# FFN inner sum on VectorE across partitions, and the last stage's inner activations on VectorE

**Profiler page.** How to read it: one execution, slowest core, us unless ns; L and a number is a source line. 1 busy time by engine, 2 the same in 40 slices (tenths; PEclk the granted TensorE clock), 3 DMA queues, 4 the chain that set the end, 5 groups by cost and what they waited for, 6 DMA issues and landing times.

```text
span 2664.4 us, 54649 instructions; the slowest of 8 cores (2651.8 to 2664.4 us)
## 1 busy us (share of the span) xinstructions
PE 2216.4 (83%) x21607; PEld 1362.6 (51%) x21866; DVE 1241.7 (47%) x2588; ACT 1491.7 (56%) x1929; POOL 497.6 (19%) x457
## 2 busy tenths in 40 slices
PE   4788788898899986788988999898987888988853
PEld 2355456566666654445554646464554444545421
DVE  3166666555555544432232332323222455766665
ACT  2232223222222222368888889787887878888720
POOL 0000000000000000010010000100000447678776
PEclk9999899999999998999999999999998989999975
DMA  9034343311111122200000000000003202212221
GB/s 292 32 80 111 86 107 84 82 56 56 56 56 56 40 87 82 70 19 8 17 23 6 22 6 18 11 18 9 8 6 106 72 25 89 87 62 84 86 81 48
DMA packets 62296, 156.12 MB, mean 59 GB/s; under 512 B 7969, under 2 KB 24353, under 8 KB 61538
## 3 DMA queue, kind: packets, MB, share of 16 engines
q1 hardware_dynamic: 59184, 143.68, 15.9%
q0 software_dynamic: 1024, 8.39, 2.4%
q10 hardware_dynamic: 1842, 0.54, 0.1%
HBM read 110.64 MB, written 58.72 MB: 64 GB/s over the span
## 4 chain that ended last, share of the span: by engine, by line
PE 62%; DVE 16%; ACT 7%; issue 6%; POOL 6%; DMA 2%; another core or an unknown queue 1%; ACTq 0%; POOLq 0%; DVEq 0%; SPq 0%
PE SB L1081 9%; PE F L1027 9%; PE AVB L1109 8%; PE AV L978 7%; PE SA L959 7%; PE F L1055 5%; ACT attB L1655 4%; DVE bnst L1157 3%; PE F L935 3%; POOL ff L826 3%; PE F L1067 3%; PE F L921 2%; PE F L1009 1%; PE F L879 1%; POOL ytB L832 1%
## 5 line engine op out<-in xcount | busy, mean ns | idle before, releaser
L1655 ACT ACTIVATE attB<-SB,negCB 128x1024 bf16<-128x1024 f32 (+3 forms) x1152 | 1153.3, 1045 | 232.1 <-PE SB L1081 180.0
L1109 PEld LDWEIGHTS AVB<-VB,attB 128*128 128x128 bf16 x8448 | 380.0, 98 | 212.1 <-issue 88.4
L1081 PE MATMUL SB<-Q,K 64*128 64x512 bf16 (+3 forms) x2304 | 434.9, 373 | 62.4 <-ACT attB L1655 61.4
L1109 PE MATMUL AVB<-VB,attB 128*128 128x65 bf16 x8448 | 455.1, 195 | 16.7 <-DVE ctxn L1468 12.2
L1617 ACT ACTIVATE attA<-SA,cst 128x256 bf16<-128x256 f32 x272 | 124.9, 467 | 343.6 <-PE SA L959 339.7
L1027 PE MATMUL F<-BT,wrB 128*128 128x512 bf16 x923 | 264.7, 384 | 23.1 <-DVE K L1407 6.8
L959 PE MATMUL SA<-qbA,XT 128*128 128x256 bf16 (+1 forms) x2176 | 276.0, 272 | 5.0 <-ACT attA L1617 4.9
L978 PE MATMUL AV<-Va,attA 128*128 128x512 bf16 x983 | 270.1, 397 | 4.7 <-issue 1.1
L1261 DVE TENSOR_TENSOR asum<-asum,attA 128x256 f32<-128x256 f32 (+1 forms) x256 | 106.7, 417 | 329.0 <-ACT attA L1617 326.0
L959 PEld LDWEIGHTS SA<-qbA,XT 128*128 128x128 bf16 x2176 | 210.5, 99 | 84.1 <-issue 11.3
L807 POOL TENSOR_SCALAR_AFFINE_SELECT attB<-attB 128x256 bf16<-128x256 bf16 x160 | 65.6, 410 | 767.9 <-ACT attB L1655 767.9
(11 more groups left out here) (167 smaller groups left out, 2518.8 us busy)
## 6 DMA issues: line engine op xcount, KB each, us to landing
xp<-x SPq DMA_DIRECT2D x64, 512.0 KB, 5.3
xs<-xp SPq DMA_DIRECT2D x32, 512.0 KB, 3.3
xtB<-xs SPq DMA_DIRECT2D x32, 512.0 KB, 8.0
out<-xtB SPq DMA_DIRECT2D x32, 512.0 KB, 3.5
b_scr<-lntA SPq DMA_DIRECT2D x32, 256.0 KB, 2.4
btin<-b_scr SPq DMA_DIRECT2D x32, 256.0 KB, 6.4
c_scr<-ctxT SPq DMA_DIRECT2D x64, 128.0 KB, 1.9
CTX<-c_scr SPq DMA_DIRECT2D x8, 1024.0 KB, 5.8
```

The costliest lines, as they stand in the source:

```text
L1081: mm = e.matmul(M.SB[g % 2][:, h, qo:512], M.K[p % NR][64 * h:64 * h + 64, kc * 128:(kc + 1) * 128], M.Q[p % NR][64 * h:64 * h + 64, q0 + ...
L1109: mm = e.matmul(M.AVB[:, h, 66 * t:66 * t + 65], M.attB[:, g % 3, h, t * 128:(t + 1) * 128], M.VB[p % NR][:, kc, h, 0:65], start=(n == 0 a ...
L1655: q.on(e.activation(M.attB[:, g % 3, :, qo:512], M.SB[g % 2][:, :, qo:512], AF.Exp, bias=M.negCB[:, 8 * p + i:8 * p + i + 1])).then_inc(P. ...
```

**Old kernel.**

| what | value |
|---|---|
| time, median of 3 (range) | 2668.73 us (2667.24 to 2920.74) |
| profiled execution, its own time | 2665.97 us |
| its span, slowest core | 2664.4 us (cores 2651.8 to 2664.4) |
| busy over the span | PE 83%, ACT 56%, DVE 47%, POOL 19% |
| 300 to 600 us, of 300.00 us | PE 260.98, DVE 177.42, POOL 10.46 |
| 800 to 1000 us, of 200.00 us | PE 178.67, DVE 100.96, POOL 1.69 |
| 2200 to 2400 us, of 200.00 us | PE 174.62, ACT 167.99, DVE 132.25, POOL 143.83 |
| 2500 to 2600 us, of 100.00 us | PE 64.97, DVE 65.66, POOL 76.81; granted clock 0.84 |
| chain of waits from 2200 us, POOL `ff` L826 | 13.7% |
| DVE add, 128x256 f32 (L1261) | 417 ns |
| DVE eviction into `g_aug` (L1344) | 456 ns |

**Computes.**

```python
x = x + attn_a(layernorm(x))          # one head of width 1024, causal
x = x + ffn(layernorm(x))
x = x + attn_b(layernorm(x))          # 16 heads of 64, causal; ends in its own layernorm
x = x + ffn(layernorm(x))             # the same FFN weights

def ffn(x, Win, bin_, W1, b1, W2, b2, Wout, bout):      # M = 64, INNER = 16
    s = einsum('btd,dm->btm', x, Win) + bin_
    h = relu(s[..., None] * W1 + b1)
    g = einsum('btmh,mh->btm', h, W2) + b2
    return einsum('btm,md->btd', g, Wout) + bout
```

**Patch.**

`Fstack` is gone, and `Fsum` on VectorE takes its place: one operation adds the two accumulators over all 128 partitions, a second adds the lower half of the partitions (`ff[64:128]`), the upper half and the constant straight into `g_aug`. `Fhid` on GpSimd is gone: phase B uses the phase A form of `Fmid`, all on VectorE, two terms at a time. No PSUM bank is used between `Fproj` and `Fout`. The scheduler's assumed durations follow.

```diff
 def ffn_pieces(ph, u):
     out += [one(0.0, "Fmid", ph, u, j) for j in range(0, 8, 2)]
-    out += [sliced(2, 0.45, "Fstack", ph, u)]
+    out += [one(0.0, "Fsum", ph, u)]
...
 class Stage:
     PE = {"op": 0.22, "Ftr": 0.13,
-          "Fproj": 0.23, "Fstack": 0.45, "Fout": 0.25, "ctr": 0.25}
+          "Fproj": 0.23, "Fout": 0.25, "ctr": 0.25}
...
-           "Fmid": 0.5, "Fstack": 0.45, "Fout": 0.7, "ctr": 0.45, "bfin": 1.3}
+           "Fmid": 1.95, "Fsum": 1.0, "Fout": 0.7, "ctr": 0.45, "bfin": 1.3}
-    POOL = {"ostat": 2.4, "onorm": 4.8, "Fhid": 0.7}
+    POOL = {"ostat": 2.4, "onorm": 4.8}
...
 def o_lanes():
-        for j in range(8):
-            mid += [one(0.0, "Fhid", "B", u, j)]
-            mid += [one(0.0, "Fmid", "B", u, j - 1)] if j else []
-        mid += [one(0.0, "Fmid", "B", u, 7)]
-        mid += [sliced(2, 0.45, "Fstack", "B", u)]
+        mid += [one(0.0, "Fmid", "B", u, j) for j in range(0, 8, 2)]
+        mid += [one(0.0, "Fsum", "B", u)]
...
 def gpsimd_program(q, plan, tb, M, P, dr):
-        elif kind == "Fhid":
-            ph, u, j = a
-            b, use = tb.bank["Fproj", ph, u]
-            q.wait_ge(P.f_out[b], use)
-            q.wait_ge(P.d_g, 8 * (NQA + u) + j - 1)
-            q.on(e.tensor_scalar(M.ff[:, 1 + j % 2, :], M.ff[:, 0, :], M.w1p[:, j:j + 1],
-                                 M.nb1p[:, j:j + 1], ALU.mult, ALU.max)).then_inc(P.g_h, 1)
...
 def tensor_program(q, plan, tb, M, P):
-        elif kind == "Fstack":
-            ph, u, s = a
-            if s == 0:
-                bank(it[:-1])
-            b = tb.bank[it[:-1]][0]
-            q.wait_ge(P.d_g, 8 * (u + (NQA if ph == "B" else 0)) + 7 + s)
-            mm = e.matmul(M.F[b][0:64, 0:QA], M.stack2, M.ff[:, 3 + s, :], start=(s == 0),
-                          stop=(s == 1))
-            if s == 1:
-                mm.then_inc(P.f_mm[b], 1)
         elif kind == "Fout":
             ph, u, t, oh = a
             bk = bank(it)
-            out_of_bank(("Fstack", ph, u))
+            q.wait_ge(P.d_ga, ffn_nth(ph, u) + 1)
...
 def vector_program(q, plan, tb, M, P, dr):
-        elif kind == "Fmid" and a[0] == "B":
...
-        elif kind == "Fstack" and a[2] == 1:
-            ph, u = a[:2]
-            if u > 0 or ph == "B":
+        elif kind == "Fsum":
+            ph, u = a
+            n = ffn_nth(ph, u) + 1
+            q.wait_ge(P.d_g, 8 * n)
+            q.on(e.tensor_tensor(M.ff[:, 3, :], M.ff[:, 3, :], M.ff[:, 4, :], ALU.add)
+                 ).then_inc(P.d_gs, 1)
+            if n > 1:
                 b, use = tb.bank[("Fout",) + ((ph, u - 1) if u else ("A", NQA - 1)) + (1, 1)]
                 q.wait_ge(P.f_mm[b], use)
             own(("fprep",))
-            bk, freed = in_bank(it[:-1])
-            q.on(e.tensor_scalar(M.g_aug[0:64, :], bk[0:64, 0:QA], M.gcon[0:64, :], None,
-                                 ALU.add)).then_inc(freed, 1)
+            q.wait_ge(P.d_gs, n)
+            q.on(e.scalar_tensor_tensor(M.g_aug[0:64, :], M.ff[0:64, 3, :], M.gcon[0:64, :],
+                                        M.ff[64:128, 3, :], ALU.add, ALU.add)
+                 ).then_inc(P.d_ga, 1)
```

More of the change, by code:

```diff
@@ L276, in needs @@
             return ([("Ftr",) + a[:2] + (t,) for t in range(2)]
-                    + ([("Fmid", a[0], a[1] - 1, 7)] if a[1] else []))
-        if k == "Fhid":
-            return [("Fproj",) + a[:2]] + ([("Fmid",) + a[:2] + (a[2] - 2,)] if a[2] > 1 else [])
+                    + ([("Fmid", a[0], a[1] - 1, 6)] if a[1] else []))
         if k == "Fmid":
-            return [("Fhid",) + a]
-        if k == "Fstack":
-            return [("Fmid",) + a[:2] + (7,)]
+            return [("Fproj",) + a[:2]]
         if k in ("Fout", "Fstore"):
-            return [("Fstack",) + a[:2]]
+            return [("Fsum",) + a[:2]]
         if k == "pload" and a[0] >= 2:
@@ L338, in put @@
                 self.pool = max(self.pool, t) + self.POOL[k]
-                if k != "ostat":
+                if k == "onorm":
                     t = self.pool
@@ L512, in plan_b @@
     st.rest()
-SLICES = {"Ttr": 4, "Ftr": 4, "Fproj": 4, "Fstack": 2, "q": 4, "v": 8, "btr": 4, "kq": 8,
+SLICES = {"Ttr": 4, "Ftr": 4, "Fproj": 4, "q": 4, "v": 8, "btr": 4, "kq": 8,
           "bv": 4, "op": 8}
@@ L640, in six, with ffn_nth @@
     return [M.SA[0], M.SA[1], M.AVA[0][0], M.AVA[0][1], M.AVA[1][0], M.AVA[1][1]][u % 6]
+def ffn_nth(ph, u):
+    return u + (NQA if ph == "B" else 0)
 def key_blocks(c):
@@ L1299, in vector_program @@
                  ).then_inc(freed, 1)
-        elif kind == "Fmid" and a[0] == "B":
[L1301 to L1314, removed]
         elif kind == "Fmid":
             ph, u, jj = a
-            n = 8 * u + jj
+            n = 8 * ffn_nth(ph, u) + jj
             if jj == 0:
@@ L1320, in vector_program @@
                 q.wait_ge(P.d_gp, 2)
-                if u > 0:
-                    b, use = tb.bank["Fstack", "A", u - 1]
-                    q.wait_ge(P.f_mm[b], use)
+                q.wait_ge(P.d_ga, ffn_nth(ph, u))
             for j in (jj, jj + 1):
@@ L1661 @@
 SEMS = ("d_const d_bn d_mv d_aff d_fprep d_gp d_cast d_evac d_sq d_cc d_neg d_asum d_rec d_x1 d_h "
-        "d_g d_bconst d_z d_tri d_bsq d_csel d_pm d_pq d_cv d_bneg d_bden d_brec d_ctxn d_yg "
+        "d_g d_gs d_ga d_bconst d_z d_tri d_bsq d_csel d_pm d_pq d_cv d_bneg d_bden d_brec d_ctxn d_yg "
         "a_cast a_evac a_ln a_rstd a_cln a_cc a_exp a_cvl a_cv a_bexp "
-        "g_const g_mask g_bconst g_tri g_bmask g_xb g_yg g_x3 g_h p_prod p_s p_av p_bs p_bav "
+        "g_const g_mask g_bconst g_tri g_bmask g_xb g_yg g_x3 p_prod p_s p_av p_bs p_bav "
         "cst_in f_in wb_cast gb_in wo_in").split()
```

**Outcome.** Slower: a run takes 1.2% more time than it did.

The changed kernel is slower: the ratio to the kernel before is 1.0124, 95% interval 1.0108 to 1.0141, 2702 us against 2669 us (medians; forecast: 2628 us). Two of its four runs had one die at a much lower granted clock and are left out, as are such runs of every kernel here.

A forecast was written before the change was run, and what follows sets the result against it. TensorE was taken to bound the stage up to 1100 us, ScalarE's exponentials the second attention, GpSimd's FFN operations to matter at the end. Gains of 10 and 30 us: 2668 less 40 gives 2628 us, range 2598 to 2656.

The forecast's parts named there:

- The first stage: 10 us gained by freeing 16 us of TensorE: Up to 1100 us: dropping the fp32 matmul frees about 1.0 us of TensorE a unit, 16 units; 10 us gained.
- where TensorE already waits only 0.9 us are added: First stage: VectorE's add and combining operation end the wait 0.9 us later; matmul and most of the eviction wait vanish.
- VectorE takes the hidden terms at about 407 ns: End stage: GpSimd loses 128 operations, 174 us; VectorE takes them at about 407 ns, 52 us.
- VectorE gets back 43.5 us of idleness and 20 us of slow multiply-adds: End stage: idleness before VectorE's multiply-adds goes, and up to 20 us if these fall from 690 to 480 ns.
- A unit's inner work falls from 12 to 8 us, worth 20 us, and 10 more from TensorE's waits: End stage: shorter serial inner work gains about 20 us, TensorE's waits and matmuls partly go; 30 us counted.
- The way to the other side: End stage: delayed eviction and normalisation turn the gain into a 25 us loss, exceeding the first 10; about 2685 us.
- VectorE's 59 us more: End stage: VectorE's added work, 52 us for the hidden terms and about 7 us for the sums.

**Why the prediction was wrong.**

The forecast was 40 us faster, 2628 us; the kernel became about 33 us slower, 2702 us. The main cause is in the end stage, 25 us: GpSimd still runs the last layernorm's long operations there, and VectorE's new operations take turns with them instead of running beside them, so that the inner sum's operations took 147 us of VectorE in place of 98 us with those GpSimd operations cut to one column. With that cut made in the kernel before as well, the end stages of the two kernels differ by 2 us, so 23 of the 25 us are gone. The other 8 us are lost in the first stage, where taking the matmul out of the plan put the output matmuls directly behind the sum that they need.

- **The first stage: 10 us gained by freeing 16 us of TensorE.** Wrong, 8 us lost. The step that failed is that where TensorE already waits only 0.9 us are added. The matmul's two slices were also what spread the FFN's pieces over attention steps; the sum counts as nothing in the plan, so the first output matmul is issued right behind it. TensorE's waits there grew from 28.7 to 43.5 us and its time at 1.2 GHz from 75 to 123 us on the first core. With nothing changed but the sum counted as 0.9 us of filler, the first attention ended 31.6 us sooner, 23.7 us sooner than in the kernel before: the gain was there, more than forecast, and the plan gave it away.
- **VectorE takes the hidden terms at about 407 ns.** This is the mis-sized term. They took 634 ns, and the first two products of a unit 945 in place of 348 ns: 128 x 227 + 32 x 597 ns = 48 us more. The 407 ns came from the first stage, where GpSimd is nearly idle (10 us of 300). In the end stage one unit took 8.3 us for four operations while GpSimd worked and another 1.3 us for the same four while it did not.
- **VectorE gets back 43.5 us of idleness and 20 us of slow multiply-adds.** The rows came out so: the wait is gone, and 690 became 476 ns. But the time of those multiply-adds above 480 ns was the same standing behind GpSimd, which the forecast took for something that would go away. It moved to the operations that now come first.
- **A unit's inner work falls from 12 to 8 us, worth 20 us, and 10 more from TensorE's waits.** It holds where GpSimd is idle: there one unit took 6.6 us from its first hidden term to the end of its sum. Another, with GpSimd at work, took 16.8 us, and TensorE waited 13.4 us for it; its waits for the sum in this stage rose from 34.0 to 58.5 us where they should have fallen. With GpSimd's layernorm operations cut to one column in both kernels, the end stages were equal (609.1 and 606.9 us): without the standing the move costs next to nothing, but over the whole stage it earns nothing either. With the cut it gained 8.7 us up to the last exponential and lost 10.5 us behind it, and the same 10.5 us are lost without the cut.
- **The way to the other side** was VectorE's 59 us more delaying the attention output's eviction and the normalisation, a 25 us loss in the end stage. The size came out, yet the range, which ended at 2656 us, left it out; and it came out partly by luck, since the cause was not the 59 us but the standing that came with them. TensorE's waits for the normalised attention output did grow, from 27.5 to 43.4 us in the end stage.

The Trainium skill, page "VectorE: DVE Perf Modes", section "Mode 2×_2P — use both read ports for one tensor", counts a one-source fp32 operation from SBUF to SBUF among those that use both of VectorE's read ports. The hidden terms and first products are of that kind, and it is they that stood behind GpSimd here. The trace of the kernel before had shown the risk: the longest of the multiply-adds took 2652 ns there against a median of 484 (tile `ff`, whole span; count, shortest/median/longest ns, first and last start):

```profile
...
L1313 DVE SCALAR_TENSOR_TENSOR ff<-ff,cst x96: 431/484/2652, 2107.5 to 2654.3; 128x256 f32<-128x256 f32 x96
...
```

What stays open: why moving the sum alone, with the hidden terms left on GpSimd, made the end stage 46 us longer, more than both parts together. TensorE waited 60.4 us for the sum there, hardly more than with both parts (58.5 us), but stood at 1.2 GHz for 212 us of the stage against 179, and 30 us of the loss lie behind the last exponential; no run took it apart. The 10.5 us that both parts together lose behind the last exponential are open too: they do not hang on GpSimd's layernorm.

**What to carry to other kernels.**

Before work is moved from GpSimd to VectorE, look at what GpSimd keeps doing in that stretch, and take the price from a stretch where both work, not from one where GpSimd is idle. A matmul that is taken out of an interleaved plan is also a spacer: give its successor the same distance from what it waits for, or the engine's wait and the clock behind it cost more than the matmul did. When the two parts of a change act in different stages, mark the stages' borders in the trace and judge each part there.

**What the runs showed of the hardware.**

- VectorE and GpSimd took turns, one operation each: under four GpSimd operations of 2.34 to 2.85 us in a row VectorE's 0.4 us operations came out one per turn, 2.42 to 2.50 us each behind the first. Splitting GpSimd's operations into four left the kernel's time as it was (1.0113 against 1.0124), and the turns became shorter and more.
- Which VectorE operations stood differed with the kernel: multiply-adds before (690 ns mean, 485 with GpSimd's layernorm cut), hidden terms and first products after (634 and 945 ns, 406 and 346 with the cut), all three with GpSimd's operations in quarters (590, 639 and 533 ns). What decides it was not tried.
- Not every VectorE operation stood: the batch-norm statistics took 682 ns in the changed kernel and 682 ns with GpSimd's layernorm cut.
- One VectorE operation that adds partitions 64 to 127 to partitions 0 to 63 of the same tile took 480 ns in the median, the same as a multiply-add without the shift.
